# Routed experts: four buffers for gathered token rows, and a gather five tiles ahead

### Which function is being tuned?

```python
def _layernorm(x, axis=-1, eps=1e-05):
    m = jnp.mean(x, axis=axis, keepdims=True)
    v = jnp.var(x, axis=axis, keepdims=True)
    return (x - m) / jnp.sqrt(v + eps)
...
        qkv = x @ W_qkv.T
        ...
        q = phi(q)
        k = phi(k)
        kv_cumsum = jnp.cumsum(k * v, axis=2)
        k_cumsum = jnp.cumsum(k, axis=2)
        out = q * kv_cumsum / (q * k_cumsum + EPS)
        out = out.transpose(0, 2, 1, 3).reshape(b, l, d)
        return out @ W_out.T * HD ** (-0.5)
...
            shared = jnp.einsum('ti,hi->th', jax.nn.silu(x @ sh_gate_w.T) * (x @ sh_up_w.T), sh_down_w)
            logits = x @ router_weight.T
            probs = jax.nn.softmax(logits.astype(jnp.float32), axis=-1)
            top_v, top_i = jax.lax.top_k(probs, TOP_K)
            top_v = top_v / top_v.sum(axis=-1, keepdims=True)
            combine = (jax.nn.one_hot(top_i, E, dtype=top_v.dtype) * top_v[..., None]).sum(axis=1)
            out = jnp.zeros_like(x)
            for e in range(E):
                gu = x @ gate_up_proj[e].T
                gate, up = (gu[:, :I_MOE], gu[:, I_MOE:])
                cur = jax.nn.silu(gate) * up @ down_proj[e].T
                out = out + cur * combine[:, e:e + 1]
            out = out + jax.nn.sigmoid(x @ shared_gate_w.T) * shared
...
    x = x + _layernorm(_L0_attn_ref(_layernorm(x, axis=-1), L0_attn_W_qkv, L0_attn_W_out), axis=-1)
    x = x + _layernorm(_L0_ffn_ref(_layernorm(x, axis=-1), ...), axis=-1)
```

### What does the change do?

`xg` becomes a ring of four buffers instead of two, each with a semaphore of its own. In GpSimd's step j the gather is that of tile j+5 instead of tile j+3; before the loop six tiles are gathered instead of four. The wait ahead of the gather in the loop stays at the same count, j+2 transposes. The buffers that follow `xg` in the work area move up by two buffers' size.

```diff
--- before.py
+++ after.py
@@ -61,6 +61,8 @@
 HT_TILES = HALF // P
 UNITS = 2 * SHC
 LAG = 2
+XG_RING = 4
+XG_AHEAD = XG_RING + 1
 
 
 
@@ -217,7 +219,7 @@
 
         start(3, 0)
         stage = [part(wk, 3, EXP) for _ in range(2)]
-        xg = [part(wk, 3, D).bitcast(F16) for _ in range(2)]
+        xg = [part(wk, 3, D).bitcast(F16) for _ in range(XG_RING)]
         xgT = [chunked(part(wk, 3, KC * P).bitcast(F16), 2 * KC) for _ in range(2)]
         g_act, h = ([part(wk, 3, I_MOE) for _ in range(2)] for _ in range(2))
         start("plan", at[1] - KC * GROUP)
@@ -1133,7 +1135,7 @@
 
         bX, bG, bU, bH, bY = banks[0], banks[1], banks[2], banks[3], banks[4:6]
         s_xi = [sem(f"tokens_in{r}") for r in range(AHEAD)]
-        s_xg = [sem(f"xg_in{r}") for r in range(2)]
+        s_xg = [sem(f"xg_in{r}") for r in range(XG_RING)]
         s_xt, s_xo = sem("xg_T"), sem("xg_T_out")
         s_eg, s_eu, s_esg, s_eh = sem("e_gate"), sem("e_up"), sem("e_silu"), sem("e_hidden")
         s_ehh, s_ehl, s_ht, s_hto, s_ey, s_eyo = (sem(k) for k in (
@@ -1284,9 +1286,10 @@
                                         in_=y_sb[r], in_offset=None, compute_op=ALU.add).then_inc(s_scd, 16)
 
             def step(j, u):
-                if is_before(j, LAST - 2):
-                    pool.wait_ge(s_xt, j + 2)
-                    gather((u + 3) % 2, (u + 3) % AHEAD, (j + 3) // AHEAD if isinstance(j, int) else round_of(j, u + 3))
+                if is_before(j, LAST + 1 - XG_AHEAD):
+                    g = u + XG_AHEAD
+                    pool.wait_ge(s_xt, j + XG_AHEAD - XG_RING + 1)
+                    gather(g % XG_RING, g % AHEAD, (j + XG_AHEAD) // AHEAD if isinstance(j, int) else round_of(j, g))
                 pool.wait_ge(s_scd, j * 16)
                 alone(pool, "pool")
                 pool.sem_inc(s_yfree, 1)
@@ -1299,12 +1302,11 @@
             loop_round = [0]
             pool.sem_inc(s_yfree, 2)
             pool.wait_ge(s_rows, 1)
-            gather(0, 0, 0)
-            gather(1, 1, 0)
-            pool.wait_ge(s_xt, 1)
-            gather(0, 2, 0)
-            pool.wait_ge(s_xt, 2)
-            gather(1, 3, 0)
+            for t in range(XG_RING):
+                gather(t, t, 0)
+            for t in range(XG_RING, XG_AHEAD + 1):
+                pool.wait_ge(s_xt, t - XG_RING + 1)
+                gather(t - XG_RING, t, 0)
             pool.wait_ge(s_ffn, 1)
             scatter(0, 0, 0)
             with pool.Fori(0, ROUNDS) as m:
@@ -1442,6 +1444,7 @@
                 return nc.tensor.matmul(bank, left[1], right[0], start=False, stop=last)
 
             def x_transpose(j, r, loads):
+
                 pe.wait_ge(s_xg[r], loads * 16 + 16)
                 if not isinstance(j, int) or j:
                     pe.wait_ge(s_xo, j)
@@ -1490,12 +1493,12 @@
 
             def step(j, u):
                 if is_before(j, LAST):
-                    x_transpose(j + 1, (u + 1) % 2, (j + 1) // 2 if isinstance(j, int) else half_of(u + 1))
+                    x_transpose(j + 1, (u + 1) % XG_RING, (j + 1) // XG_RING if isinstance(j, int) else ring_of(u + 1))
                 gate_up(j, u % 2, lambda: h_transpose(j - 1, (u + 1) % 2))
                 e_down(j - 1, (u + 1) % 2)
 
-            def half_of(ahead):
-                return loop_round[0] * (ROUND // 2) + ahead // 2
+            def ring_of(ahead):
+                return loop_round[0] * (ROUND // XG_RING) + ahead // XG_RING
 
             loop_round = [0]
             pe.wait_ge(s_planned, 1)
```

### Where does the old version spend its time?

The page is one execution under the profiler, slowest core; times in us unless marked ns, Lnnn a source line. Parts: engine busy times, 40 slices in busy tenths (PEclk is TensorE's granted clock), DMA queues, the critical chain, the costliest instruction groups (busy, mean ns, idle before and its releaser), DMA issues.

```text
span 1889.9 us, 31894 instructions
## 1 busy us (share of the span) xinstructions
PE 1593.8 (84%) x11161; PEld 1019.0 (54%) x11162; DVE 1067.3 (56%) x1892; ACT 673.4 (36%) x1072; POOL 574.0 (30%) x534
## 2 busy tenths in 40 slices
PE   3425999999999999999999999988797788888840
PEld 1214666665666665676676676655454455555520
DVE  7867775874865865856767565443333333332336
ACT  3135434434434334434335333433232332222214
POOL 2222323322333332232232242032322232333327
PEclk9767999999999999999999999998888988998975
DMA  8002002013012021021011114234434444444456
GB/s 334 0 0 83 27 35 76 27 41 73 26 44 75 24 62 53 24 75 47 27 57 54 50 57 150 80 68 102 101 63 105 101 85 99 100 94 74 107 142 244
DMA packets 71295, 145.88 MB, mean 77 GB/s; under 512 B 17936, under 2 KB 17936, under 8 KB 69648
## 3 DMA queue, kind: packets, MB, share of 16 engines
q1 hardware_dynamic: 52416, 103.13, 16.7%
q0 software_dynamic: 18768, 41.24, 11.4%
HBM read 91.32 MB, written 53.02 MB: 76 GB/s over the span
## 4 chain that ended last, share of the span: by engine, by line
PE 60%; DVE 15%; issue 10%; DMA 10%; POOL 3%; ACT 2%; POOLq 0%; DVEq 0%; ACTq 0%; SPq 0%
PE bank L1020 15%; PE bank L1022 14%; PE bank L1021 14%; DMA work<-xn_rows,tok 8%; PE bank L1440 5%; PE bank L1442 4%; PE bank L1441 4%; DVE work L852 2%; DVE work L835 2%; PE bank L1029 2%; DVE work L1397 1%; DVE work L740 1%; PE bank L1449 1%; POOL ffn_rows L1283 1%; PE bank L1477 1%
## 5 line engine op out<-in xcount | busy, mean ns | idle before, releaser
L1020 PE MATMUL bank<-work,expert_w 128*128 128x256 f16 (+1 forms) x1792 | 533.6, 298 | 37.7 <-ACT expert_w L646 19.5
L1021 PE MATMUL bank<-work,expert_w 128*128 128x256 f16 (+1 forms) x1792 | 533.2, 298 | 0.0
L1022 PE MATMUL bank<-work,expert_w 128*128 128x256 f16 (+1 forms) x1792 | 533.0, 297 | 0.0
L1440 PE MATMUL bank<-expert_w,work 128*128 (+1 forms) x781 | 277.1, 355 | 15.7 <-issue 13.6
L1441 PE MATMUL bank<-expert_w,work 128*128 (+1 forms) x781 | 276.5, 354 | 0.0
L1442 PE MATMUL bank<-expert_w,work 128*128 (+1 forms) x781 | 276.4, 354 | 0.0
L1020 PEld LDWEIGHTS bank<-work,expert_w 128*128 128x128 f16 x1792 | 176.2, 98 | 117.5 <-issue 21.4
L1283 POOL DMA_INDIRECT ffn_rows<-work,tok x71 | 114.0, 1606 | 399.0 <-DVE work L1397 353.4
L1021 PEld LDWEIGHTS bank<-work,expert_w 128*128 128x128 f16 x1792 | 176.2, 98 | 77.3 <-issue 3.6
L1022 PEld LDWEIGHTS bank<-work,expert_w 128*128 128x128 f16 x1792 | 176.3, 98 | 64.0 <-issue 4.2
L1390 DVE COPY work<-bank 128x512 f16<-128x512 f16 x71 | 30.1, 425 | 239.0 <-PE bank L1477 239.0
(11 more groups left out here) (187 smaller groups left out, 2404.2 us busy)
## 6 DMA issues: line engine op xcount, KB each, us to landing
expert_w<-w_gate_up_in SPq DMA_DIRECT2D x32, 352.0 KB, 3.1
work<-w_gate_up_in SPq DMA_DIRECT2D x8, 1408.0 KB, 6.9
work<-x_in SPq DMA_DIRECT2D x8, 1024.0 KB, 7.3
x_rows<-work SPq DMA_DIRECT2D x8, 1024.0 KB, 4.3
xn_rows<-work SPq DMA_DIRECT2D x8, 1024.0 KB, 4.4
ffn_rows<-expert_w SPq DMA_DIRECT2D x32, 256.0 KB, 2.1
expert_w<-ffn_rows SPq DMA_DIRECT2D x8, 1024.0 KB, 6.8
expert_w<-w_down_main_in SPq DMA_DIRECT2D x16, 256.0 KB, 2.5
```

Source lines behind the costliest of these rows:

```text
L1020: nc.tensor.matmul(bank, left[0], right[0], start=first, stop=False)
L1021: nc.tensor.matmul(bank, left[0], right[1], start=False, stop=False)
L1022: return nc.tensor.matmul(bank, left[1], right[0], start=False, stop=last)
L1440: nc.tensor.matmul(bank, left[0], right[0], start=first, stop=False)
```

### What were the times without the change?

| | |
|---|---|
| median of 3 runs | 1881.01 us (1878.83 to 1884.64) |
| the profiled execution, span | 1889.9 us |
| TensorE (PE) busy | 1593.8 us, 84% |
| VectorE (DVE) busy | 1067.3 us, 56% |
| ScalarE (ACT) busy | 673.4 us, 36% |
| GpSimd (POOL) busy | 574.0 us, 30% |
| queue of the indirect DMAs | 18768 packets, 41.24 MB |

### Faster or slower?

New time over old: 0.9317, so faster.

| | median | range | runs |
|---|---|---|---|
| before | 1881.01 us | 1878.83 to 1884.64 | 3 |
| changed | 1750.24 us | 1749.67 to 1752.23 | 3 |

The ratio is 0.9317 with a 95% interval of 0.9281 to 0.9352: 131 us less. The profiled execution spans 1750.1 us, against 1889.9 us before.

A forecast was written before the change was run, and what follows sets the result against it. TensorE was taken as busiest in the routed stage, its only large wait being for gathered rows. Waits of 71.8 us plus 40 us of clock gave 112 us, so 1881 - 112 = 1769 us; predicted 1770 us, range 1748 to 1825.

The forecast's parts named there:

- the 71.8 us of waits for rows go nearly whole: Routed stage: TensorE's 34 waits for gathered rows, 71.8 us, about 2.1 us at every second tile, should nearly vanish.
- about three steps of TensorE instead of one: GpSimd's gathers in the routed stage: issued two tiles earlier, each gets about three steps to land instead of one.
- the clock gives back about 40 us: Routed stage: some 45 us are lost to TensorE's lowered clock; with the pauses gone, about 40 us should come back.
- The forecast's own count of the loss, 45 us: TensorE in the routed stage: about 4 us in each 50 lost to the clock, some 45 us over the stage.
- The sum: Whole kernel: 71.8 us of waits plus 40 us of clock make 112 us, so 1881 - 112 = 1769 us.
- What was to eat some of the gain: Routed stage: a 6.5 us step nears the scatter's 4.9 us plus waits; VectorE's weight splitting delays evictions in 40 tiles.
- The way to a slower time: Tile j+5's token list queues behind a 2 MB weight load, GpSimd stalls, scatters lag: about 1895 us; slower 0.03.

### Why was the prediction right, and where its sum was short?

**The main cause.** Before, each gather was issued too late, and TensorE paused for it at about every second tile. The pauses cost their own length and lowered TensorE's clock for the work around them. The change asks for each gather two tiles earlier. It took 130.8 us off (1881.01 to 1750.24 us). With the four buffers kept and only the distance put back to three tiles, the kernel took 1890.04 us (ratio to the kernel before 1.0017, interval 0.998 to 1.0054), so the buffers as such are worth nothing. With the two old buffers kept and each gather only moved ahead of one scatter in GpSimd's order, it took 1753.54 us (ratio 0.9326, interval 0.9265 to 0.9387), the same gain as the change's 0.9317 (0.9281 to 0.9352). The cause is the place of the gather.

**How the lateness is read.** The chain of waits of the kernel before around one pause (start us, length, what the time went to):

```profile
1605.17 0.23 PE bank L1442
1605.43 0.82 DVE work L1397
...
1607.10 0.43 POOL ffn_rows L1283
1607.52 1.46 issue
1608.98 4.23 DMA work<-xn_rows,tok
...
1613.33 0.62 PE bank L1449 x8
```

The last matmul of a step releases VectorE's eviction, this the scatter (L1283), and only behind it in GpSimd's program comes the gather, which lands at 1613.21 us. From the end of one step to the rows are 7.8 us, and TensorE has one step of work, 6.3 us, to do meanwhile: it pauses. The rhythm of one pause in two tiles comes from the pause itself. The gather for the tile between was issued at 1598.49 us, right behind the pause that ended at 1596.60 us, and TensorE's slowed step behind that pause lasted until 1605.23 us, long enough for the rows to land. In the changed kernel the transposes of rows follow at the bare length of a step:

```profile
1600.39 0.61 PE L1452 MATMUL bank<-ident,work 128*128 128x128 f16 x8
1606.69 0.61 PE L1452 MATMUL bank<-ident,work 128*128 128x128 f16 x8
1613.00 0.61 PE L1452 MATMUL bank<-ident,work 128*128 128x128 f16 x8
```

That is 6.3 us a tile or 12.6 us a pair, where the pairs between 1579 and 1645 us took 15.1 to 16.8 us before.

**Step: the 71.8 us of waits for rows go nearly whole.** Right: no such wait is left in the changed kernel. (The mean of 2.1 us a wait hid two kinds: 30 waits of about 1.6 us, and four of 2.9 to 6.8 us beside loads of expert weights.) The forecast gave each gather about three steps of TensorE instead of one, and that was more than was needed: with a distance of four tiles instead of five, 1.6 us of these waits stayed and the kernel took 1752.29 us.

**Step not taken: what comes with a pause.** The sum left out the line of 13.6 us that read as "issue" before gate and up, in 29 waits. It was a follower of the pauses: after a pause the first matmul of gate and up started about 0.5 us after the transposes, and without pauses the line is 0.8 us. With it the idle term measures 85.2 us instead of 71.8 us (296.1 us of TensorE's idle time in the profiled span before, 210.9 us after).

**Step: the clock gives back about 40 us.** The mechanism held and the size was low: the same 11161 matmuls took 54.6 us less (1593.8 to 1539.2 us). In stretches of 50 us the granted clock between 1250 and 1800 us lay between 0.86 and 0.93 before; in the changed kernel it was 1.00 from 1250 us to the end of TensorE's work there. The low clock stood right behind the pauses, where TensorE was busy all the time, as in these rows of the kernel before (the pause had ended at 1596.60 us):

```profile
1598.00:1600.00 2.00, 2.00 (x10) 1.08 (x8) 0.00 (x0) 0.28 (x1) 1.17 (x2) 0.58 0.88 150
1600.00:1602.00 2.00, 2.00 (x13) 1.41 (x12) 0.50 (x2) 0.55 (x1) 0.00 (x0) 0.57 0.77 175
```

Counted in slices of 1 us over the stage, busy time multiplied by the missing share of the clock comes to 50.5 us before and 3.1 us after, so the clock accounts for some 47 of the 54.6 us; the other 7 us are not assigned. The forecast's own count of the loss, 45 us, was near this. It kept 40 us of it without a reason, and nearly all of it came back. That pauses do lower the clock was shown by filling them: three matmuls of constants a tile in front of the wait, about 45 us of work in all, made the kernel before faster, 1858.19 us (ratio 0.9883, interval 0.9818 to 0.9948), with the clock at 1.00 in the second half of the stage (from 1550 to 1750 us). Of the 25.4 us of waits that remained there, 20.5 us stood in four waits, one beside each load of expert weights in the stage, and from 1250 us on only at these did the clock still fall (to 0.52 from 1302 to 1306 us, behind the first). The Trainium skill says under "Perfetto Trace Analysis", in Matmul Optimizations, that the matmul engine scales its power with its utilization, so that matmuls should run back to back in batches; the traces agree as far as the granted clock goes, 1.00 at 50.00 of 50 us busy and 0.87 at 38.64.

**The sum.** Predicted were 72 us of waits and 40 us of clock, 112 us together, and a time of 1770 us; measured in the profiled spans 85.2 + 54.6 = 139.8 us. The terms were short by 13.2 and 14.6 us, 28 us together. Between the medians the gain is 130.8 us, as the profiled execution of the kernel before was 8.9 us longer than the median. The middle of the forecast was 20 us too slow for this reason, and the range of 1748 to 1825 us held the 1750.24 us with only 2 us to spare.

**What was to eat some of the gain.** A step of 6.5 us was said to come near the scatter's 4.9 us plus its waits. It did, and for some time it was too much, but it cost little. In the changed kernel between 1400 and 1480 us the chain runs through the scatters:

```profile
1422.66 0.82 DVE work L1399
1423.52 5.34 DMA ffn_rows<-work,tok
1429.08 0.82 DVE work L1399
1429.94 5.27 DMA ffn_rows<-work,tok
1435.43 0.82 DVE work L1399
1436.29 6.49 DMA ffn_rows<-work,tok
```

A scatter is issued when the one before it has landed. From a landing to the next issue GpSimd takes 1.1 us (1428.86 to 1429.94 us), and the eviction that the chain shows in between is that of a later tile: by the program the same landing frees its output buffer, and where no eviction stands between two scatters the step is 1.1 us too. That makes 6.4 to 7.6 us a tile here, above TensorE's 6.3 us. VectorE's evictions then wait for a free output buffer, and TensorE now and then for VectorE. TensorE took 72.9 us for the 11 tiles from 1413.95 to 1486.84 us, where 11 steps of 6.31 us are 69.4 us: it lost 3.5 us. Eleven scatters took 73.8 us there (1403.41 to 1477.20 us), 4.4 us above eleven such steps, so TensorE loses most of what the scatters lag.

**The way to a slower time.** The forecast feared that the list of tokens, loaded only a step before its gather, would queue behind a load of expert weights and hold GpSimd. This did not happen: in both traces GpSimd waited once for a list, at the start (15.7 and 15.8 us). The slowest gathers stand beside the weight loads. The line of all gathers, before and after:

```profile
DMA to landing us min/median/max: 3.3/4.2/9.2
```

```profile
DMA to landing us min/median/max: 3.3/4.2/8.8
```

Before, the gathers beside the four weight loads of the stage made TensorE wait 2.9, 6.6, 6.5 and 6.8 us, 22.9 of the 71.8 us; in the changed kernel none is waited for. The Trainium skill says under "Perfetto Trace Analysis", in Optimization Strategy, that a gap which repeats on the engine that should be saturated can mean too few buffers. Here the gap did repeat, and it was not the buffers: with two buffers kept and the gathers one scatter earlier, the 71.8 us of waits fell to 1.3 us.

### What carries over to other kernels?

When an engine waits for a prefetch, look first at what stands in front of the prefetch in the program of the engine that issues it. Here GpSimd's in-order program placed the prefetch behind a store and so made it as late as the store's own input; moving it ahead of the store gave all that more buffers gave. When a pause of TensorE is priced, add the clock: here 85 us of idle time came with 55 us of slower matmuls.

### What did the runs show of the hardware?

- Pauses of 1.5 to 2 us, once in about 16 us, came with a mean granted clock of 0.90 to 0.93 in the stretches between 1550 and 1800 us. With the pauses filled by matmuls that compute nothing of use it was 1.00 there up to 1750 us, and the kernel got faster with more work in it, 1858.19 against 1886.18 us.
- An indirect gather of 128 rows of 2 KB took 4.2 us to land in the median and 8.8 to 9.2 us at most, and a gather issued at 1288.6 us in the kernel before, 0.9 us behind the start of a 2 MB load of expert weights, was waited for until 1297.9 us. That the load stretches it is read from their coincidence; it was not tried without the load.
- Scatters with accumulation took 4.9 us in the median, and 5.3 to 6.5 us in the stretch shown above. What lengthens them there was not settled.
